# Cross attention of a decoder: all sixteen divisions of a group on GpSimd, the next group's input splits behind them

## The edit

GpSimd divides all sixteen units in order. It still splits one tile of the output weights after each of units 2, 4, 6 and 8. The six input splits of the next group, which stood between the even divisions and behind them, all follow the last division. ScalarE's division is gone, and TensorE waits for one counter instead of two.

```diff
             def scale_prob(g, u):
                 sl = u % PSLOTS
                 pool.wait_ge(inverted, g * NU + u + 1)
-                pool.tensor_tensor(prob[:, sl], prob[:, sl], rden[:, sl:sl + 1].to_broadcast([P, SC]), ALU.mult).then_inc(even_ready, 1)
+                pool.tensor_tensor(prob[:, sl], prob[:, sl], rden[:, sl:sl + 1].to_broadcast([P, SC]), ALU.mult).then_inc(divided, 1)
...
-                for u in range(0, NU, 2):
+                for u in range(NU):
                     scale_prob(g, u)
-                    if 2 <= u < 2 + 2 * REP1:
+                    if 2 <= u < 2 + 2 * REP1 and u % 2 == 0:
                         split_wout(g, u // 2 - 1)
-                    elif not last:
-                        split_cross_tile(pool, m, s, g + 1, 0 if u == 0 else u // 2 - REP1)
                 if not last:
-                    for n in range(NU // 2 - REP1, NC):
+                    for n in range(NC):
                         split_cross_tile(pool, m, s, g + 1, n)
...
             def turn_prob(g, u):
-                pe.wait_ge((even_ready, odd_ready)[u % 2], g * (NU // 2) + u // 2 + 1)
+                pe.wait_ge(divided, g * NU + u + 1)
...
-            def scale_prob(g, u):
-
-                sl = u % PSLOTS
-                act.wait_ge(inverted, g * NU + u + 1)
-                act.activation(prob[:, sl], prob[:, sl], ACT.Copy, scale=rden[:, sl:sl + 1]).then_inc(odd_ready, 1)
-
...
-                    if u >= 2 and u <= NU and u % 2 == 0:
-                        scale_prob(g, u - 1)
```

More of the change, by code:

```diff
@@ L1305, in cross_attention @@
         vT_copied, v_turned, v_moved, v_split = sem("vT_copied"), sem("v_turned"), sem("v_moved"), sem("v_split")
-        scored, masked, exped, inverted, even_ready, odd_ready, turned = (
-            sem("scored"), sem("masked"), sem("exped"), sem("inverted"), sem("even_ready"), sem("odd_ready"),
-            sem("turned"))
+        scored, masked, exped, inverted, divided, turned = (
+            sem("scored"), sem("masked"), sem("exped"), sem("inverted"), sem("divided"), sem("turned"))
         prob_moved, prob_split, weighed, o_moved, o_split, out_ready, x_summed = (
```

## The computation

```python
q = rmsnorm(heads(x @ Wq.T), q_norm_w)          # 32 heads of 128
k = rmsnorm(heads(ctx @ Wk.T), k_norm_w)        # 8 heads
v = heads(ctx @ Wv.T)
p = softmax(q @ k.T / sqrt(128) + mask)         # per batch and head: 256 x 512
x = x + (p @ v) @ Wo.T
```

## The kernel as it stood

| what | value |
|---|---|
| median of 3 runs | 1344.16 us (1344.13 to 1344.77) |
| profiled execution: own time, span | 1343.62 us, 1341.8 us |
| TensorE matmul busy | 1190.4 us (89%) |
| VectorE busy | 835.3 us (62%) |
| GpSimd busy | 782.9 us (58%) |
| ScalarE busy | 681.8 us (51%) |
| GpSimd divisions | 64, 1041 ns each |

### One profiled run, no edit

The page is one execution under the profiler, slowest core; times in us unless marked ns, Lnnn a source line. Parts: engine busy times, 40 slices in busy tenths (PEclk is TensorE's granted clock), DMA queues, the critical chain, the costliest instruction groups (busy, mean ns, idle before and its releaser), DMA issues. The chain is left out here.

```text
span 1341.8 us, 20276 instructions
## 1 busy us (share of the span) xinstructions
PE 1190.4 (89%) x6224; PEld 899.8 (67%) x6224; DVE 835.3 (62%) x1467; ACT 681.8 (51%) x1448; POOL 782.9 (58%) x638
## 2 busy tenths in 40 slices
PE   7998777679999999999946999999999999999834
PEld 4676344467777777777735777777777777777623
DVE  2465544766866877768567646464646565656586
ACT  0576001436537346364314857575757575757432
POOL 1690015758669687694137848485858585756250
PEclk9699878799999999999977999999999999999957
DMA  9100000212222112220006011010101010200020
GB/s 354 56 2 2 1 0 0 63 40 72 71 70 70 63 55 82 66 70 31 31 5 223 24 30 50 24 55 23 55 16 63 16 63 8 70 0 31 0 36 31
DMA packets 29335, 67.79 MB, mean 51 GB/s; under 512 B 4656, under 2 KB 6384, under 8 KB 26736
## 3 DMA queue, kind: packets, MB, share of 16 engines
q1 hardware_dynamic: 27856, 64.51, 14.8%
q10 hardware_dynamic: 1440, 2.79, 0.6%
HBM read 66.04 MB, written 1.25 MB: 50 GB/s over the span
## 5 line engine op out<-in xcount | busy, mean ns | idle before, releaser
L77 PE MATMUL ps<-xT_hi,mx_win_hi 128*128 128x512 f32 x320 | 136.9, 428 | 0.0
L1129 DVE SCALAR_TENSOR_TENSOR mx_xc<-ps,mx_convw,mx_xc 128x510 f32<-128x510 f32 x144 | 107.1, 745 | 42.3 <-ACT mx_xc L1047 29.6
L78 PE MATMUL ps<-xT_rest,mx_win_hi 128*128 128x512 f32 x320 | 126.7, 396 | 0.0
L79 PE MATMUL ps<-xT_hi,mx_win_rest 128*128 128x512 f32 x320 | 126.7, 396 | 0.0
L1614 DVE CUSTOM_DVE_ANT_0 xa_neg<-ps,xa_nmask 128x512 f32<-128x512 f32 x128 | 88.2, 690 | 59.3 <-PE ps L79 57.0
L94 POOL TENSOR_TENSOR mx_win_rest<-mx_win,mx_win_hi 128x512 fp32r<-128x512 f32 x80 | 117.2, 1465 | 6.3
L1530 ACT ACTIVATE xa_prob<-xa_neg,xa_nmax 128x512 f32<-128x512 f32 x128 | 92.6, 723 | 52.8 <-DVE xa_nmax L1614 52.3
L92 POOL TENSOR_TENSOR mx_win_hi<-mx_win,zero 128x512 fp32r<-128x512 f32 x80 | 91.3, 1141 | 43.3 <-DMA mx_win<-in_win 24.2
L1597 DVE TENSOR_TENSOR xa_neg_rest<-xa_neg,xa_sq_hi 128x512 fp32r<-128x512 f32 x48 | 51.0, 1063 | 82.7 <-ACT xa_sq_hi L1515 82.7
L1627 DVE TENSOR_TENSOR xa_probT_rest<-ps,xa_probT_hi 128x512 fp32r<-128x512 f32 x128 | 87.5, 684 | 14.3 <-ACT xa_probT_hi L1540 13.8
L92 POOL TENSOR_TENSOR mx_wout_hi<-mx_wout,zero 128x512 fp32r<-128x512 f32 x32 | 40.1, 1254 | 87.3 <-DMA mx_wout<-in_wout 87.3
(11 more groups left out here) (287 smaller groups left out, 3430.4 us busy)
## 6 DMA issues: line engine op xcount, KB each, us to landing
mx_win<-in_win SPq DMA_DIRECT2D x80, 256.0 KB, 2.5
xa_win<-in_xwin SPq DMA_DIRECT2D x48, 256.0 KB, 2.6
mx_wout<-in_wout SPq DMA_DIRECT2D x8, 1024.0 KB, 4.8
xa_wout<-in_xwout SPq DMA_DIRECT2D x8, 1024.0 KB, 4.8
ctx<-in_ctx SPq DMA_DIRECT2D x1, 2048.0 KB, 14.0
xa_ctxT<-in_ctxT SPq DMA_DIRECT2D x2, 1024.0 KB, 8.1
wqkv<-in_wqkv ACTq DMA_DIRECT2D x4, 384.0 KB, 7.5
xT<-in_xT SPq DMA_DIRECT2D x4, 256.0 KB, 7.5
```

The source lines that it names most:

```text
L77: pe.matmul(out, a_hi, b_hi, start=start and n == 0, stop=False)
L78: pe.matmul(out, a_hi, b_lo, start=False, stop=False)
L79: last = pe.matmul(out, a_lo, b_hi, start=False, stop=stop and n == len(terms) - 1)
L1129: dve.scalar_tensor_tensor(out=acc[:, :, n:], in0=src[:, :, 0:S - n], scalar=s.convw[:, bass.ds(g, 1), j, KC - 1 - n], in1=acc[:, :, n:], ...
```

## Expected

TensorE was taken to bound the cross attention, busy 36.02 of 37.00 us in a group's units. A loss of about 0.45 us per group, 3.6 us over eight, gave 1344.2 + 3.6 = 1347.8 us, range 1341.8 to 1351.0.

## Measured

New time over old: 1.0074, so slower.

The changed kernel takes 1355.32 us (median of 5 runs, 1352.71 to 1356.80); the kernel before, run beside it, 1344.77 us (1344.13 to 1347.39). The ratio is 1.0074, 95% interval 1.0061 to 1.0087: slower by 10.6 us, or 0.7%. The sign is the one that was forecast, the size about three times the 3.6 us of the sum, and the time lies outside the range. The profiled execution after took 1356.80 us, its span is 1355.0 us.

What follows compares the result with a forecast made beforehand.

Steps and rivals of the forecast that it cites:

- The sign: Whole kernel: slower by over 0.2% had chance 0.57, within 0.2% 0.33, faster by over 0.2% 0.10.
- the 3.6 us of the sum: Cross attention: a loss of about 0.45 us per group, 3.6 us over eight groups.
- TensorE bounds the cross attention, so ScalarE's relief returns little: One group's units: TensorE busy 36.02 of 37.00 us; shorter ScalarE work can return about 1 us per group.
- The 0.1 us a group that was still credited to the relief: A group's units: taking eight divisions off ScalarE returns about 0.1 us.
- GpSimd needs 4.36 us for a pair of divisions and a split, and falls behind: Units among the four output-weight splits: GpSimd takes 4.36 us per pair, TensorE about 4.2, so GpSimd falls behind.
- forecast 0.3 and 0.58: A group's units: division 5 comes 0.3 us late, mostly absorbed by a gap; division 9 makes its transpose 0.58 us late.
- 0.45 us a group: Cross attention: net loss per group, about 0.45 us, with late divisions costing and ScalarE's relief returning about 0.1 us.
- the lateness: Transpose after division 9: starts at 973.82 instead of 973.24, 0.58 us late, with some 0.13 us after the division's end.
- The moved input splits end some 14 us after the last division, before their first late reader: no cost: After a group's last division: moved input splits end some 14 us later, before their first late reader, at no cost.

Runs made afterwards that it cites:

- both edits: Changed kernel with ScalarE dividing units 3, 5, 7 and 9 and the last input split after the next group's first key split: 1344.78 us, ratio 1.0005.

## Review

### Why the prediction was right in sign and wrong in size

The main cause: the change costs 10.6 us (1344.8 to 1355.3) through two losses per group (a group is one of the eight turns of the cross attention's loop), and the larger one was not in the forecast. By the profiled stretches, 10.9 us in all, 6.4 us come from a collision between the moved input splits and VectorE: the last split runs on GpSimd just as VectorE subtracts the rounded squares from the squares for the next group's first normalization (its first rest of squares); that subtraction lasts 1.82 us instead of 0.69, and TensorE stands idle for it, 0.91 us in each of the seven passages between groups. With only the last split moved behind the next group's first key split, the passages fell from 41.82 back to 40.90 us and the kernel from 1355.3 to 1350.3 us. The other 4.5 us are late divisions, 0.53 us in a group's units (0.8 in the first). With four odd units given back to ScalarE alone, a group's units fell from 28.18 to 27.66 us and the kernel only to 1353.6 us; those runs had a lower mean granted clock, and compared at equal clock 4.0 us came back. With both edits the kernel took 1344.8 us, the time before, and no third loss is left. The sign was not luck: with the late divisions as the only loss the kernel is still slower than before, 1350.3 us, inside the forecast range of 1341.8 to 1351.0.

- "TensorE bounds the cross attention, so ScalarE's relief returns little": right. ScalarE's busy time in a group's units fell from 28.32 to 24.04 us, and the kernel with neither loss but with twelve of the sixteen divisions on GpSimd is no faster than the one before (ratio 1.0005, 0.9994 to 1.0017). The 0.1 us a group that was still credited to the relief did not come: TensorE's longest gap in the units, a wait for VectorE, shrank from 0.68 to 0.56 us, but with both edits the next unit's transpose stood where it had stood before (28.97 us after the first reciprocal, against 28.96).
- "GpSimd needs 4.36 us for a pair of divisions and a split, and falls behind": right, and so were the units named. The pairs start 4.36 us apart; the transposes of units 5 and 9 came 0.23 and 0.51 us late (forecast 0.3 and 0.58), and the first delay was absorbed by the gap behind it. 0.45 us a group were forecast where 0.53 were measured: the lateness was put 0.07 us too high, since the transpose followed the division's end (979.25) after 0.05 us and not 0.13, and the missing relief outweighed that. GpSimd's longer division (1.04 us against ScalarE's 0.71) cost nothing at units 11, 13 and 15, where it was not behind.
- "The moved input splits end some 14 us after the last division, before their first late reader: no cost": this is the step that failed. When the splits end was forecast rightly (1002.40, 14.2 us after the last division's end). But only who reads the split weights was asked, and not who else is held up while the splits run. VectorE, which was held up, does not read them at all.

That such collisions exist could have been read from the page before. VectorE's rest of squares stands there with a mean of 1063 ns, while VectorE's masking and its rest of the probabilities, also 128 x 512, have 690 and 684. After the change it is 1228. These are the lines of the page before and of the page after (line, engine, operation, count; busy us and mean ns of one; idle time before it and what ended it):

```profile
L1597 DVE TENSOR_TENSOR xa_neg_rest<-xa_neg,xa_sq_hi 128x512 fp32r<-128x512 f32 x48 | 51.0, 1063 | 82.7 <-ACT xa_sq_hi L1515 82.7
```

```profile
L1586 DVE TENSOR_TENSOR xa_neg_rest<-xa_neg,xa_sq_hi 128x512 fp32r<-128x512 f32 x48 | 58.9, 1228 | 74.8 <-ACT xa_sq_hi L1512 74.8
```

A mean above the undisturbed length hides a mixture. In the kernel before it is this, in the timeline some 12 us after the undisturbed one at 995.06, where GpSimd splits the keys:

```profile
1006.86 1.28 POOL L94 TENSOR_TENSOR xa_kT_rest<-xa_kT,xa_kT_hi 128x512 fp32r<-128x512 f32 x1
1006.92 1.79 DVE L1597 TENSOR_TENSOR xa_neg_rest<-xa_neg,xa_sq_hi 128x512 fp32r<-128x512 f32 x1 [1.25 <-ACT xa_sq_hi L1515]
...
1008.43 0.40 PE L79 MATMUL ps<-xT_hi,xa_win_rest 128*128 128x512 f32 x1
1008.76 0.50 PE L1410 MATMUL ps<-xa_sq_hi,xa_ones 128*128 128x512 f32 x1
1009.10 0.39 PE L1411 MATMUL ps<-xa_neg_rest,xa_ones 128*128 128x512 f32 x1
```

It ends 0.57 us after GpSimd's operation, as the new collision does (1002.95 against 1002.40: 0.55 us). Here the sum that reads it had little more than that time to spare, and its two matmuls lose 0.2 us in all (0.33 and 0.34 us from the one before instead of 0.23); at the first subtraction about the same length costs 0.92. That the moved splits would reach the first one could be estimated too: the group's last reciprocal came at 980.80 before, a division starts some 0.27 us behind its reciprocal and keeps GpSimd for 1.00, and six splits take 14.2 us, so they would end near 996.3, behind the subtraction's start at 995.06. The Trainium skill, page "SBUF — State Buffer", section "SBUF: two separate sides", says that VectorE and GpSimd share a pair of memory ports as an exclusive lock, which a VectorE operation with two SBUF inputs needs against a GpSimd operation that reads SBUF, and which whoever starts first keeps for its whole instruction. The traces agree: VectorE's subtraction began 0.02 us behind GpSimd's and ended 0.55 us behind its end, and VectorE's subtractions with one operand in PSUM, under the same splits, kept their 0.68 us (last section).

### What to carry to other kernels

When work is moved to a place where its engine was idle, look up what the other engines do in that stretch, and not only when the result is read: here a split that nobody needed yet cost 0.91 us a group by meeting one subtraction. A group of instructions whose mean stands well above the usual length for its shape is to be opened into single instructions, since an operation that is held up is booked as busy and not as waiting. Where an engine gives one result to a bound engine and has other work between, compare its period with that engine's (4.36 against 4.2 us here) and not its share of busy time.

### What the hardware showed beyond that

The hold-up goes by operands. Under GpSimd's work in the changed kernel VectorE's subtractions with an operand in PSUM keep their length: at least 45 of them lie wholly within GpSimd's busy time in the cross attention, each of 0.67 to 0.69 us. Two of these (both engines):

```profile
988.15 1.04 POOL L92 TENSOR_TENSOR xa_win_hi<-xa_win,zero 128x512 fp32r<-128x512 f32 x1
...
988.71 0.68 DVE L1622 TENSOR_TENSOR xa_oT_rest<-ps,xa_oT_hi 128x512 fp32r<-128x512 f32 x1
...
989.27 1.29 POOL L94 TENSOR_TENSOR xa_win_rest<-xa_win,xa_win_hi 128x512 fp32r<-128x512 f32 x1
...
989.50 0.69 DVE L1616 TENSOR_TENSOR xa_probT_rest<-ps,xa_probT_hi 128x512 fp32r<-128x512 f32 x1
```

It also goes the other way. With the last split moved behind the key split, GpSimd's next key subtraction began 0.04 us behind VectorE's and took 1.80 us, where 1.29 is usual (timeline of that kernel, VectorE and GpSimd):

```profile
1006.60 0.69 DVE L1589 TENSOR_TENSOR xa_neg_rest<-xa_neg,xa_sq_hi 128x512 fp32r<-128x512 f32 x1 [1.15 <-ACT xa_sq_hi L1515]
...
1006.64 1.80 POOL L94 TENSOR_TENSOR xa_kT_rest<-xa_kT,xa_kT_hi 128x512 fp32r<-128x512 f32 x1
```
